# A mixing schedule with shorter distances between its steps, and six early batches, in a two-layer mixture-of-experts kernel

## The edit

It sets the mixing's constants anew, moves some steps within a group, makes part of the tile table ahead of the last group's slots, and lets the second experts take six batches from buffers that group 7 is not sent from. Core of the diff:

```diff
-MIX0 = 70
-KEYS0 = MIX0 - 6
-ROWS0 = MIX0 + 19
-SEND0 = MIX0 + 42
+MIX0 = 64
+KEYS0 = MIX0 - 4
+ROWS0 = MIX0 + 20
+SEND0 = MIX0 + 40
...
-                  "b": [h_x[:, m] for m in (2, 0, 1)]}
-        x_first = {"a": [], "b": [h_x[:, NB - 1]]}
+                  "b": [h_x[:, m] for m in (1, 2, 0)]}
+        X_EARLY = 6
...
         def batch_buffer(L, m):
-            first, ring = x_first[L.name], x_ring[L.name]
-            return first[m] if m < len(first) else ring[(m - len(first)) % len(ring)]
+            ring = x_ring[L.name]
+            if L is L1 and m < X_EARLY and m % len(ring) == 0:
+                return h_x[:, NB - 1]
+            return ring[m % len(ring)]
...
@@ slots(L), on SP
-                    elif m >= 2:
-                        sp.wait_ge(row_st1[m - 2], 16 * GT * L1.K * (NG // SL1))
+                    elif m == 2:
+                        sp.wait_ge(row_st1[0], 16 * GT * L1.K * (NG // SL1))
...
-                            sp.wait_ge(q["t_done"], HB * (m - len(x_ring[L.name]) + 1) + (0 if L is L0 else 2))
+                            sp.wait_ge(q["t_done"], HB * (m - len(x_ring[L.name]) + 1))
...
+                        if L is L1 and m == X_EARLY:
+                            sp.wait_ge(row_st1[1], 16 * GT * L1.K * (NG // SL1))
...
-                    if j == unit_from(KC * g + KC - 1) + 16:
+                    if j == unit_from(KC * g + KC - 1) + 17:
...
@@ TensorE: states_back from p 14 to 15; rows_turned 6, 8 to 5, 7; second_logits 10 to 9; ranks 15 to 13
@@ ScalarE, loads of the results of four tokens
-                    for i, step in enumerate((0, 0, 6, 9)):
+                    for i, step in enumerate((0, 0, 5, 7)):
...
@@ ScalarE: both halves of the rows' norm at p 4 (4, 5), of the keys' at p 3 (4, 5); rows_out 6, 8 (7, 9); key_deviations 1 (2); exponentials_of 11 (12)
@@ VectorE
+            def tiles_after(L, g):
+                n = L.tiles
+                acc, end = r_l[L.name]["acc"][:, 0:n], r_l[L.name]["endc"][:, g:g + 1]
+                dve.drain()
+                if g == 0:
+                    dve.tensor_scalar(acc, tile_no[:, 0:n], end, None, ALU.is_ge)
+                else:
+                    dve.scalar_tensor_tensor(acc, tile_no[:, 0:n], end, acc, ALU.is_ge, ALU.add)
...
-                        step = sums_from(t // GT) + 3 + 3 * (t % GT) + part // 2
+                        step = sums_from(t // GT) + 3 + 2 * (t % GT) + part // 3
...
@@ VectorE: kept 10 to 11, mixed 12 to 13, residual 15 to 16, key_scales 3 to 2, less_largest 11 to 10, second_choices 13 to 12, second_weights 16 to 13, slots_of 19, 21, 22 to 14, 16, 19
+                if j == ROWS0 + GROUP_STEPS * (NG - 1) + 1:
+                    groups_needed(L1)
+                elif j == ROWS0 + GROUP_STEPS * (NG - 1) + 3:
+                    for g in range(NG - 1):
+                        tiles_after(L1, g)
 
             first_experts()
-            groups_needed(L1)
+            tiles_after(L1, NG - 1)
+            tiles_counted(L1)
             tiles_of_experts(L1, 2)
```

More of the change, by code:

```diff
@@ L409, in flamingo @@
         t_in = [sem(f"t_in{s}") for s in range(2)]
-        xf_in = sem("xf_in")
         s_in, s0 = t_in, 16 * ((NT - GT) // 2)
@@ L451, in flamingo @@
         for g in range(NG - 1):
-            assert sums_from(g) + 15 <= KEYS0 + GROUP_STEPS * g
+            assert sums_from(g) + 11 <= KEYS0 + GROUP_STEPS * g
         def units_at(j):
@@ L508, in batch_buffer @@
         def batch_buffer(L, m):
-            first, ring = x_first[L.name], x_ring[L.name]
-            return first[m] if m < len(first) else ring[(m - len(first)) % len(ring)]
+            ring = x_ring[L.name]
+            if L is L1 and m < X_EARLY and m % len(ring) == 0:
+                return h_x[:, NB - 1]
+            return ring[m % len(ring)]
         def batch_landed(L, m):
-            first, nb = len(x_first[L.name]), len(x_ring[L.name])
-            return (xf_in, 0) if m < first else (lay[L.name]["x_in"][(m - first) % nb], (m - first) // nb)
+            nb = len(x_ring[L.name])
+            return lay[L.name]["x_in"][m % nb], m // nb
         def result_buffer(L, i):
@@ L694, in slots @@
                 q = lay[L.name]
-                nb = len(x_first[L.name]) + len(x_ring[L.name])
+                nb = len(x_ring[L.name])
                 rows = xs_d[L.name].rearrange("(n p) c -> p n c", p=P)
@@ L1325, in mixing @@
                         keys_turned(u)
-                    elif p == 14:
+                    elif p == 15:
                         states_back(u)
                 for g, p in rows_at(j):
-                    if p == 6:
+                    if p == 5:
                         rows_turned(g, 0)
-                    elif p == 8:
+                    elif p == 7:
                         rows_turned(g, 1)
-                    elif p == 10:
+                    elif p == 9:
                         second_logits(g)
-                    elif p == 15:
+                    elif p == 13:
                         ranks(L1, g)
@@ L1662, in mixing @@
                 for g, p in rows:
[L1663 to L1669, removed]
+                    if p == 4:
+                        rows_normalised(g, 0)
+                        rows_normalised(g, 1)
+                    elif p in (6, 8):
+                        rows_out(g, (p - 6) // 2)
+                if kp == 3:
+                    keys_normalised(kg, 0)
+                    keys_normalised(kg, 1)
+                if any(p in (4, 7) for u, p in units) or any(p in (1, 11) for g, p in rows) or kp == 1:
                     act.preload_act_table_set("natural_log_exp_and_others")
@@ L1675, in mixing @@
                         logarithms(u)
-                if kp == 2:
+                if kp == 1:
                     key_deviations(kg)
@@ L1680, in mixing @@
                         row_deviations(g)
-                    elif p == 12:
+                    elif p == 11:
                         exponentials_of(L1, g)
@@ L1987, in groups_needed, with tiles_counted @@
                 dve.tensor_copy(need_w[0:1, 0:n], need).then_inc(need_ready, 1)
+            def tiles_after(L, g):
[6 more added lines that the diff above has]
+                    dve.scalar_tensor_tensor(acc, tile_no[:, 0:n], end, acc, ALU.is_ge, ALU.add)
+            def tiles_counted(L):
+                r, n = r_l[L.name], L.tiles
+                dve.drain()
+                dve.tensor_copy(r["acc_h"][:, 0:n], r["acc"][:, 0:n]).then_inc(tiles_done, 1)
             def tiles_of_experts(L, nth):
                 r, E, n = r_l[L.name], L.E, L.tiles
[L1992 to L1998, removed]
                 dve.wait_ge(tiles_sum, nth)
@@ L2110, in _ @@
             groups_needed(L0)
+            for g in range(NG):
+                tiles_after(L0, g)
+            tiles_counted(L0)
             tiles_of_experts(L0, 1)
@@ L2413, in mixing @@
                         past_weighted(u)
-                    elif p == 10:
+                    elif p == 11:
                         kept(u)
-                    elif p == 12:
+                    elif p == 13:
                         mixed(u)
-                    elif p == 15:
+                    elif p == 16:
                         residual(u)
@@ L2424, in mixing @@
                     moments_from_stats(part_of(g), wk_var)
-                elif p == 3:
+                elif p == 2:
                     key_scales(g)
@@ L2434, in mixing @@
                         row_scales(g)
-                    elif p == 11:
+                    elif p == 10:
                         less_largest(L1, g)
+                    elif p == 12:
+                        second_choices(g)
                     elif p == 13:
-                        second_choices(g)
-                    elif p == 16:
                         second_weights(g)
-                    elif p in (19, 21, 22):
-                        slots_of(L1, g, ((19, 21, 22).index(p),))
+                    elif p in (14, 16, 19):
+                        slots_of(L1, g, ((14, 16, 19).index(p),))
+                if j == ROWS0 + GROUP_STEPS * (NG - 1) + 1:
[3 more added lines that the diff above has]
+                        tiles_after(L1, g)
             first_experts()
-            groups_needed(L1)
+            tiles_after(L1, NG - 1)
+            tiles_counted(L1)
             tiles_of_experts(L1, 2)
```

## The computation

```python
x = x + tanh(g_xattn[0]) * attention(layernorm(x), ctx)         # 16 heads
x = x + tanh(g_ffn[0]) * experts0(layernorm(x))                 # 16 experts, top 6, hidden 176, and a shared one
x = x + tanh(g_xattn[1]) * wkv(w, u, k=layernorm(x), v=ctx)     # a recurrence over the 64 tokens of each sequence
x = x + tanh(g_ffn[1]) * experts1(layernorm(x))                 # 64 experts, top 8, hidden 96

def wkv_step(p, q, o, kt, vt):
    no = maximum(o, u + kt); A = exp(o - no); E = exp(u + kt - no)
    y = (A * p + E * vt) / (A * q + E)
    no2 = maximum(w + o, kt); A2 = exp(w + o - no2); E2 = exp(kt - no2)
    return A2 * p + E2 * vt, A2 * q + E2, no2, y
```

## Where the time went without the edit

| what | before |
|---|---|
| median of 3 runs | 1932.41 us (1931.71 to 1934.37) |
| the profiled execution | 1935.69 us, its span 1933.9 us |
| busy share PE, DVE, ACT, POOL | 82%, 56%, 44%, 54% |
| mean granted TensorE clock | 0.921 of full speed |
| DMA | 450.23 MB, mean 233 GB/s |

### One profiled run, no edit

How to read it: one execution, slowest core, us unless ns; L and a number is a source line. 1 busy time by engine, 2 the same in 40 slices (tenths; PEclk the granted TensorE clock), 3 DMA queues, 4 the chain that set the end, 5 groups by cost and what they waited for, 6 DMA issues and landing times.

```text
span 1933.9 us, 35510 instructions
## 1 busy us (share of the span) xinstructions
PE 1590.9 (82%) x9290; PEld 1200.3 (62%) x9290; DVE 1076.9 (56%) x3471; ACT 856.8 (44%) x2040; POOL 1038.5 (54%) x1023
## 2 busy tenths in 40 slices
PE   7989995878679999988898988541389999999982
PEld 3466664545447777666575666321379988888871
DVE  4132236566642244675858667776245577776764
ACT  3421222312125557666575756641245554454440
POOL 6050004577773333335676767667766666666652
PEclk9999997889889999999999999665689999999996
DMA  8937655994367587777685654597366688888874
GB/s 295 286 82 176 147 158 179 363 359 163 131 206 286 210 288 251 247 247 249 237 307 199 207 189 161 216 388 269 136 203 189 210 268 275 286 288 267 280 251 160
DMA packets 246482, 450.23 MB, mean 233 GB/s; under 512 B 92976, under 2 KB 175072, under 8 KB 243680
## 3 DMA queue, kind: packets, MB, share of 16 engines
q1 hardware_dynamic: 170736, 243.03, 39.6%
q0 software_dynamic: 47856, 147.81, 20.6%
q10 hardware_dynamic: 27712, 57.28, 9.1%
HBM read 282.46 MB, written 241.80 MB: 271 GB/s over the span
## 4 chain that ended last, share of the span: by engine, by line
PE 44%; DVE 14%; issue 10%; POOL 10%; DMA 9%; DVEq 6%; ACT 3%; SPq 2%; ACTq 0%; POOLq 0%
PE ps L1234 8%; PE ps L976 7%; POOL xs_b L870 6%; PE ps L1244 6%; PE ps L942 4%; PE ps L1152 4%; POOL y_b L904 4%; DMA h_x<-xs_b 3%; PE ps L1086 3%; PE ps L1169 3%; DMA s_b<-y_b 1%; PE ps L1145 1%; PE ps L1216 1%; DMA y_b<-h_y,h_ix 1%; PE ps L1224 1%
## 5 line engine op out<-in xcount | busy, mean ns | idle before, releaser
L904 POOL DMA_INDIRECT y_b<-h_y,h_ix x314 | 317.9, 1012 | 172.2 <-issue 117.9
L904 POOL DMA_INDIRECT y_a<-h_y,h_ix x208 | 208.1, 1001 | 262.9 <-ACT h_y L1556 223.3
L870 POOL DMA_INDIRECT xs_b<-h_x,slot_of x256 | 258.6, 1010 | 98.8 <-issue 78.3
L1234 PE MATMUL ps<-w_all,h_pair 128*128 x832 | 289.9, 472 | 0.0
L1152 PE MATMUL ps<-w_all,h_xT 128*128 x1280 | 268.2, 333 | 0.5 <-ACT h_xT L1499 0.5
L870 POOL DMA_INDIRECT xs_a<-h_x,slot_of x192 | 190.0, 990 | 120.4 <-issue 57.9
L1244 PE MATMUL ps<-w_all,h_pair 89*128 (+1 forms) x832 | 218.9, 385 | 1.7 <-ACT h_pair L1544 1.7
L1152 PEld LDWEIGHTS ps<-w_all,h_xT 128*128 128x128 f32 x1280 | 204.7, 194 | 3.7 <-issue 3.2
L1499 ACT COPY h_xT<-ps 128x256 f32<-128x256 f32 x320 | 119.0, 372 | 193.1 <-PE ps L1145 193.1
L1169 PE MATMUL ps<-w_all,h_hT 96*128 x640 | 196.1, 388 | 4.0 <-DVE h_y L2155 1.4
L1244 PEld LDWEIGHTS ps<-w_all,h_pair 89*128 89x128 f32 (+1 forms) x832 | 160.5, 193 | 58.7 <-issue 4.2
(11 more groups left out here) (281 smaller groups left out, 2745.7 us busy)
## 6 DMA issues: line engine op xcount, KB each, us to landing
xs_b<-void_d SPq DMA_DIRECT2D x40, 1128.0 KB, 7.9
h_x<-xs_b SPq DMA_DIRECT2D x80, 564.0 KB, 5.3
h_c<-y_a ACTq DMA_DIRECT2D x28, 768.0 KB
xs_a<-void_d ACTq DMA_DIRECT2D x16, 1128.0 KB, 13.6
w_all<-in_exp SPq DMA_DIRECT2D x6, 2560.0 KB
h_e<-xs_a SPq DMA_DIRECT2D x26, 564.0 KB, 4.5
h_x<-xs_a SPq DMA_DIRECT2D x26, 564.0 KB, 4.3
h_x<-y_b SPq DMA_DIRECT2D x28, 512.0 KB
```

The source lines that it names most:

```text
L870: pool.indirect_dma_start(xs_d[L.name], bass.IndirectOffsetOnAxis(ap=slot_of[:, g * GT + j, k:k + 1], axis=0), h_x[:, g % q["slots"], j, : ...
L904: pool.indirect_dma_start(y_d[L.name], bass.IndirectOffsetOnAxis(ap=h_l[L.name]["ix"][:, i % IX:i % IX + 1], axis=0), result_buffer(L, i), ...
L1234: m = pe.matmul(out_, h_pair[:, i % 2, c * P:(c + 1) * P], w_all0[:, bass.ds(e * L0.W + c * 2 * L0.H, 2 * L0.H)], start=False, stop=(c == ...
```

## Forecast, written ahead of the run

The first experts were taken to set the pace up to step 215, then GpSimd's sends. Net 8 us from earlier sends (13 less 5), plus 6 and 2, made 16 us: 1916 us expected, between 1904 and 1928.

## Timing with the edit

Run time stayed within half a per cent, up by 0.45%.

| | before | after |
|---|---|---|
| median | 1931.76 us (1931.2 to 1934.37, 7 runs) | 1941.56 us (1937.98 to 1946.15, 7 runs) |
| the profiled execution, its span | 1935.69 us, 1933.9 us | 1943.52 us, 1941.8 us |

The ratio is 1.0045, with a 95% interval of 1.0031 to 1.0059: slower by 0.45%, where 0.8% faster was forecast.

The account below looks back on a forecast made before the run.

Parts of the forecast that it names:

- The price of mixing among the first experts: First experts' stage: some 5.5 more steps with mixing, at 0.94 us each, add 5 us.
- The forecast's way to a slower end: Two-step token sums: VectorE waits 1.5 us on each of 14 loads, 21 us, giving 1937 us; slower end's chance 0.06.
- The tail: Second layer's sends after step 215: starting eight steps earlier leaves 10.7 fewer, at 1.25 us each, 13 us off.
- The six early batches: Second experts' start: result 14 comes 11 us after the last send instead of 17 us, 6 us more gained.
- Loads two tiles earlier: Later second experts: loading batches two tiles earlier may save 2 us of small waits.
- The tile table: Start of the second experts: an early table lets them start sooner, ahead of the same wait; little gain itself.

## Looking back

### Why the forecast was wrong

The change made the kernel slower by 0.45%, about 9 us. The main cause is that the stage of the first experts, from their first to their last result, became 17.4 us longer (653.9 to 671.3 us), where 5 us were forecast. Two parts of the change lengthen that stage, each by itself. The new order of the steps inside a group of the mixing, with the mixing's old place and the old token sums, took it to 663.5 us, 9.6 us more (the early batches and the tile table, which that kernel has too, left it at 653.9 us when alone). Token sums that follow their loads by two steps instead of three, on the kernel before, took it to 662.7 us, 8.8 us more. Either costs more time than the whole change: these two kernels took 1.0054 and 1.0099 of the time before, the change 1.0045, as its earlier place gives a part back behind the stage: from the last result of the first experts to the last send it is 178.9 and 181.4 us in those two, 167.8 us in the change. Beside it, the stretch from the last of these results to the second layer's last send, forecast as 13 us shorter, gave only 5.8 us.

**The price of mixing among the first experts.** The forecast let 5.5 more of the first experts' steps meet mixing, priced each at the mean extra time of such a step, 0.94 us, and put the new order inside a group at nothing. That was the step that failed: a mixing step has no price of its own. In the new order with three-step sums the stage took 662.4 us with the mixing four steps later than in the change and 663.5 us with it six steps later, so two steps of shift cost nothing. In the old order with two-step sums four steps cost 20.6 us (662.7 to 683.3 us), of which the stretch behind gave back 11.2 us; that kernel took 1955.9 us instead of 1950.8 us.

What the order costs is in the time of a group, its period of 24 steps: 83.7 us before, 86.1 us with the new order alone. Over a period VectorE and TensorE run the same instructions; the half of the period in which VectorE is busy 85% or more of the time grew, from 43.7 to 46.3 us in the group looked at, while the other half did not. Over four periods TensorE's waits came to 42.0 us before and 49.5 us after the change; 5.4 us of them are a wait for the choices ahead of the rank products, which the kernel before does not have. With the rank products two steps later that wait was gone, and the time, 1939.6 us, hardly better: the waits fell to 45.4 us, but the same matmuls kept TensorE busy for 294.4 us instead of 290.7 us, at a mean granted clock of 0.96 instead of 0.98. With the units of the recurrence put back to their old steps inside the new order, at the old place, the period became 87.6 us instead of 86.2 us, at a granted clock of 0.94. So no single part brought the old period back, and which operations collide is not settled; the moved steps of the keys, and those that ScalarE now does two at a time, were not tried by themselves.

**The token sums.** The forecast's way to a slower end, at a chance of 0.06, was a wait for the loads of the token sums, 1.5 us for each of 14 loads. It came, but in group 0 alone: two waits of 2.55 and 3.86 us, 6.4 us instead of 21 us, and the stage was 5.2 us late by its tile 57. The load took 8.6 us, and the three steps of 2.63 us between a load and its use had been cut to two. That this way's 1937 us lies near the measured 1941.6 us is luck: the rest came from the order. But two-step sums alone made the old schedule 1% slower, 1950.8 us. The sign of this way was right, its chance too small: a first load had taken 5.1 us, and two steps are 5.3 us.

**The tail.** Sends moved ahead by eight steps should have taken 13 us off GpSimd's path (10.7 sends at 1.25 us; by the same rows a send takes 1.28 us, as 1402.13 us is where the last of the 64 sends starts, which changes little), if GpSimd alone set the end. It did not. In the kernel before, VectorE wrote group 6's slots at 1318.3 us, 1.1 us before the first send that needs them: GpSimd and the chain that ends in these slots were tied. That chain goes from the last result of the first experts over its store, a load of 3 MB for the last group's token sums (13.6 us before, 13.3 us after) and 24 matmuls that sum them (12.9 and 11.6 us) to VectorE, which takes group 6's rows and slots behind that sum in its order. An earlier place of the mixing shortens neither the load nor the matmuls. After the change GpSimd had fewer sends and waited 9.0 us for the slots. From there to the last send, 64 sends, it is 83.8 us before and 84.2 us after. Worse, the moved steps put the 24 matmuls where VectorE had nothing else to do (a wait of 10.6 us instead of 3.5 us); with them two steps earlier, the changed kernel took 1935.8 us instead of 1941.6 us.

**The six early batches.** Six batches of the second experts that need not wait for group 7's buffer were to bring result 14 at 11 us after the last send instead of 17 us. It came at 14.0 us instead of 19.8 us: both estimates were 3 us low, and the difference held. The 6 us were too high for the whole, since the next results came at the pace of the stores (10.3 us from result 14 to result 20 instead of 8.5 us); alone on the old schedule the batches took off 3.5 us (1929.4 us).

**Loads two tiles earlier.** 2 us were taken for a line that the change does not have. **The tile table**, made in part before the last group's slots, was rightly given little: alone it measured 1.0008 of the time before (0.9991 to 1.0024).

With three-step sums, the mixing four steps later, the 24 matmuls two steps earlier and the rank products two steps later, the changed kernel took 1929.6 us, 0.39% faster than before. The old schedule with the six batches, and with GpSimd's waits for landings moved into the next group's sends, took 1923.7 us, 0.49% faster; the mended kernel with the same move took 1926.2 us, 0.50% faster by its ratio.

### What to carry to other kernels

Before a queue is credited with the work taken from it, look at the distance between its wait and the producer that comes next: here 1.1 us, and so more than half of the 13 us was not to be had. In a hand-placed schedule of in-order engines, a shift or a new order is priced by what then stands next to what, so read one period in halves by window, with the busy share of the engine that others wait for and the granted clock, rather than by a mean per step. Read a stage together with the one that it takes work from: what one gained here, the other often lost. A load's distance from its use is in steps, its landing in us: keep the margin of the group in which steps are shortest.

### What the runs showed of the hardware that was not expected

A landing that GpSimd waits for took 2.4 us ahead of group 6 in the kernel before, and 6.1 us ahead of group 5. The windows of these two waits (busy time of each engine, granted clock, DMA share, GB/s) tell them apart by the DMA engines, which ahead of group 5 carry the second experts' weights (SyncE issues their loads from 1240.7 to 1285.4 us):

```profile
1269.00:1275.00 6.00, 0.26 (x3) 0.02 (x1) 5.54 (x20) 0.00 (x0) 0.02 (x1) 0.95 1.04 403
...
1316.00:1319.00 3.00, 0.00 (x0) 0.00 (x0) 2.65 (x13) 0.00 (x0) 0.97 (x1) 0.50 0.26 96
```

With the DMA engines at a share of 1.04 the landing took 6.1 us, at 0.26 it took 2.4 us. In the 18 profiled kernels all 16 such waits at a share of 1.01 or more took 5.9 to 7.5 us, one of them ahead of group 6 (7.5 us, in the old schedule with two-step sums), and the others over 1.5 us, at 0.64 or less, took 2.4 to 3.8 us; that the load is the cause was not tried by itself. The Trainium skill, "DMA: Bandwidth & Descriptors", section "Anatomy of one DMA — SWDGE (gpsimd) path", gives some 2.0 us of fixed cost for a DMA issued from GpSimd, most of it the receipt of the last write. The quiet landings agree with it; the section has that part scale with nothing, which the long ones do not bear out, and the measurement decides. Taking the waits out of the way of the next sends brought the old schedule with the six early batches from 0.9986 to 0.9951 of the time before.
